# Gates of the first experts: spread over the partitions by DMA instead of by matmul

**Trace summary.** How to read it: one execution, slowest core, us unless ns; L and a number is a source line. 1 busy time by engine, 2 the same in 40 slices (tenths; PEclk the granted TensorE clock), 3 DMA queues, 4 the chain that set the end, 5 groups by cost and what they waited for, 6 DMA issues and landing times.

```text
span 505.7 us, 7301 instructions
## 1 busy us (share of the span) xinstructions
PE 422.3 (83%) x2282; PEld 313.7 (62%) x2282; DVE 343.5 (68%) x942; ACT 270.5 (53%) x627; POOL 261.3 (52%) x299
## 2 busy tenths in 40 slices
PE   4777998789999979968898658687888899888797
PEld 3666786568778635547777425254464698456696
DVE  4777656675986387988988687776755501799943
ACT  1565765646666558534466445355561486254441
POOL 1354889877778749626777566744410000244510
PEclk9797999999999989997999966789995999799889
DMA  8600000000000080000000000300210000000001
GB/s 355 251 1 0 2 0 3 0 0 2 0 2 0 1 295 39 2 1 0 1 1 0 3 1 0 116 1 1 98 69 1 1 1 1 1 0 0 2 1 41
DMA packets 2198, 16.36 MB, mean 32 GB/s; under 512 B 368, under 2 KB 1008, under 8 KB 1264
## 3 DMA queue, kind: packets, MB, share of 16 engines
q1 hardware_dynamic: 2160, 15.90, 8.2%
HBM read 15.38 MB, written 0.52 MB: 31 GB/s over the span
## 4 chain that ended last, share of the span: by engine, by line
PE 37%; DVE 25%; POOL 21%; issue 12%; ACT 3%; DMA 1%; POOLq 0%; DVEq 0%; ACTq 0%
POOL rounded_scores L518 8%; PE banks L900 5%; POOL pair L518 4%; POOL rounded_probsT L518 4%; DVE smax L1950 2%; PE banks L907 2%; PE banks L1042 2%; DVE scores L2069 2%; DVE region L2087 2%; DVE ln_h L1667 2%; PE banks L1195 2%; PE banks L1118 2%; PE banks L1126 2%; DVE ln_stats L1651 2%; DVE rden L2174 1%
## 5 line engine op out<-in xcount | busy, mean ns | idle before, releaser
L422 POOL TENSOR_TENSOR ln_rstd<-ln_var_eps,half_neg 128x2 f32<-128x2 f32 x32 | 22.6, 706 | 115.2 <-DVE ln_var_eps L1656 115.0
L1882 DVE TENSOR_TENSOR scores<-region,banks 128x512 f32<-128x512 f32 x64 | 43.7, 685 | 41.3 <-ACT region L1481 18.3
L1396 ACT ACTIVATE scores<-scores 128x512 f32<-128x512 f32 x48 | 30.3, 632 | 54.2 <-DVE scores L1951 32.0
L1481 ACT ACTIVATE region<-banks 128x512 f32<-128x512 f32 x68 | 40.7, 599 | 34.5 <-PE banks L811 31.3
L518 POOL TENSOR_TENSOR rounded_scores<-scores,rounded_probsT 128x512 fp32r<-128x512 f32 x32 | 42.3, 1324 | 11.1 <-ACT rounded_probsT L1488 11.1
L907 PEld LDWEIGHTS banks<-in_first,scores 128*128 128x128 f32 x192 | 24.8, 149 | 32.4 <-issue 15.2
L1685 DVE SCALAR_TENSOR_TENSOR in_first<-banks,tanh_gain,in_first 128x256 f32<-128x256 f32 x28 | 13.3, 475 | 38.7 <-PE banks L1149 29.4
L907 PE MATMUL banks<-in_first,scores 128*128 128x128 f32 x192 | 31.3, 289 | 7.7 <-ACT scores L1396 4.6
L1488 ACT CAST rounded_probsT<-scores 128x512 fp32r<-128x512 f32 x48 | 29.6, 616 | 9.7 <-DVE scores L1882 9.6
L446 POOL TENSOR_TENSOR scores<-scores 128x192 f32<-128x192 f32 x48 | 29.2, 608 | 8.7 <-ACT scores L1536 3.5
L1315 ACT COPY probsT<-banks 128x512 f32<-128x512 f32 x48 | 28.1, 585 | 8.2 <-PE banks L907 7.5
(11 more groups left out here) (310 smaller groups left out, 1278.6 us busy)
## 6 DMA issues: line engine op xcount, KB each, us to landing
in_moe0a<-p_moe0a SPq DMA_DIRECT2D x1, 2176.0 KB, 12.0
in_moe0b<-p_moe0b SPq DMA_DIRECT2D x1, 2176.0 KB, 16.7
w_high<-p_mixw SPq DMA_DIRECT2D x1, 2048.0 KB, 7.8
in_moe0b<-p_moe2b SPq DMA_DIRECT2D x1, 2048.0 KB, 8.7
in_moe0a<-p_moe2a SPq DMA_DIRECT2D x1, 2048.0 KB, 7.6
w_high<-p_gqa SPq DMA_DIRECT2D x1, 1408.0 KB, 7.1
in_first<-p_first SPq DMA_DIRECT2D x1, 1228.0 KB, 5.4
in_attn<-p_attn SPq DMA_DIRECT2D x1, 993.0 KB, 7.3
```

The costliest lines, as they stand in the source:

```text
L1396: A(S[:, i % 6, :], S[:, i % 6, :], ACT.Exp, scale=1.0 if s == 4 else SCALE[s])\
L1481: A(H1[:, i % 2, :], PS[:, 6 + i % 2, :], ACT.Gelu_apprx_tanh).then_inc(sig["h1"], 1)
L1882: tt(Hg[:, i % 2, :], H1[:, i % 2, :], PS[:, 4 + i % 2, :], ALU.mult).then_inc(sig["hg"], 1)
```

**Old kernel.**

| | before |
|---|---|
| median of 3 runs | 504.83 us |
| profiled execution, its own time | 507.53 us |
| span of that execution in the profile | 505.7 us |
| TensorE matmul busy | 422.3 us (83%) |
| VectorE busy | 343.5 us (68%) |
| ScalarE busy | 270.5 us (53%) |
| GpSimd busy | 261.3 us (52%) |
| packets of DMA, megabytes | 2198, 16.36 |

**Reference program.**

```python
logits = x @ router_weight.T
scores = jax.nn.sigmoid(logits)
_, top_idx = jax.lax.top_k(scores + expert_bias[None, :], K)     # K = 6 of E = 64
top_scores = jnp.take_along_axis(scores, top_idx, axis=1)
probs = top_scores / (jnp.sum(top_scores, axis=-1, keepdims=True) + 1e-20)
...
hmid = jax.nn.gelu(jnp.einsum('ech,ehf->ecf', xs, w1), approximate=True)
y = jnp.einsum('ecf,efh->ech', hmid, w2).reshape(E * CAP, h)
pair_w = jnp.where(valid, probs.reshape(-1)[order], 0.0)
y_pair = y[jnp.minimum(slot, E * CAP - 1)] * pair_w[:, None]
out = jnp.zeros((t, h), x.dtype).at[token_of].add(y_pair)
shared = jax.nn.gelu(x @ sw1.T, approximate=True) @ sw2.T
return (out + shared).reshape(b, s, h)
```

**Patch.** The 64 gates of a token are transposed once, as plain float32 on 64 partitions, instead of as a high and a low part on 128. For each gated step SyncE issues two transfers, each of which reads the 512 gates of one expert from its one partition and writes them to 64 partitions, into one of five slots. A slot is written again when the product that read it is done. The matmul that spread the gates and its matrix are gone. The gelu of a gated step writes back to the bank that it reads, and VectorE multiplies that bank with the slot. Banks 4 to 7 are a ring of four for the first matmuls of a step, where there were two for these and two for the gates.

```diff
-        GG = sb("gates_tok", [P, 4, 2 * E0])
-        gT = sb("gateT", [P, B * T], F32R)
+        GG = sb("gates_tok", [P, 4, E0])
+        gT = sb("gateT", [E0, B * T])
...
+        SPREAD1 = 5
+        Gs, at = carve(0, SPREAD1, 512)
+        H1, at = carve(at, 2, 512)
...
+            for n in range(2 * (STEPS1 - SHARED1)):
+
+                hf, g = divmod(n, STEPS1 - SHARED1)
+                if g == 0:
+                    sp.wait_ge(sig["gT_set"], hf + 1)
+                if n >= SPREAD1:
+                    sp.wait_ge(sig["hg"], n - SPREAD1 + 1)
+                for j in range(2):
+                    e = 2 * g + j
+                    sp.dma_start(Gs[j * HID0:(j + 1) * HID0, n % SPREAD1, :],
+                                 gT[e:e + 1, hf * HALF:(hf + 1) * HALF].unsqueeze(1).broadcast_to([1, HID0, HALF]))\
+                        .then_inc(spread[n % SPREAD1], 16)
...
-                    m = tr(bank(GT1[hf])[:, j * P:(j + 1) * P], GG[:, j, :], ident)
+                    m = tr(bank(GT1[hf])[0:E0, j * P:(j + 1) * P], GG[:, j, :], ident)
...
-                        if i >= 2:
-                            pe.wait_ge(sig["h1"], i - 1)
-                        three(bank(6 + i % 2), w1, m, hThi[:, t], hTlo[:, t], True, True).then_inc(sig["mA"], 1)
+                        if i == 0:
+                            pe.wait_ge(sig["q0_sub"], B)
+                        if i >= 4:
+                            pe.wait_ge(sig["h1"], i - 3) if shared1(i - 4) else pe.wait_ge(sig["hg"], gated1(i - 4))
+                        three(bank(4 + i % 4), w1, m, hThi[:, t], hTlo[:, t], True, True).then_inc(sig["mA"], 1)
                         if i == SHARED1:
                             values24(2)
-                            pe.wait_ge(sig["spread_set"], len(CUT1) - 1)
-                        if m == SHARED1:
-                            pe.wait_ge(sig["gT_set"], hf + 1)
-                        if not shared1(i):
-
-                            if gated1(i) > 2:
-                                pe.wait_ge(sig["hg"], gated1(i - 2))
-                            g = m - SHARED1
-                            mm(bank(4 + i % 2), spread64[:, g * P:(g + 1) * P], gT[:, t], start=True, stop=True)\
-                                .then_inc(sig["mG"], 1)
...
-                    if i >= 2:
-                        act.wait_ge(sig["h_lo"], i - 1) if shared1(i - 2) else act.wait_ge(sig["hg"], gated1(i - 2))
-                    A(H1[:, i % 2, :], PS[:, 6 + i % 2, :], ACT.Gelu_apprx_tanh).then_inc(sig["h1"], 1)
+                    if shared1(i) and i >= STEPS1:
+                        act.wait_ge(sig["h_lo"], i - STEPS1 + 1)
+                    A(H1[:, i % 2, :] if shared1(i) else PS[:, 4 + i % 4, :], PS[:, 4 + i % 4, :],
+                      ACT.Gelu_apprx_tanh).then_inc(sig["h1"], 1)
...
-                g = gT[:, hf * HALF:(hf + 1) * HALF]
-                link(cp(g, PS[:, GT1[hf], :]))
-                tt(g[64:128, :], PS[64:128, GT1[hf], :], g[64:128, :].bitcast(F32), ALU.subtract)\
-                    .then_inc(sig["gT_set"], 1)
+                cp(gT[:, hf * HALF:(hf + 1) * HALF], PS[0:E0, GT1[hf], :]).then_inc(sig["gT_set"], 1)
...
-                        dve.wait_ge(sig["mG"], gated1(i))
-                        tt(Hg[:, i % 2, :], H1[:, i % 2, :], PS[:, 4 + i % 2, :], ALU.mult).then_inc(sig["hg"], 1)
+                        n = gated1(i) - 1
+                        dve.wait_ge(spread[n % SPREAD1], 32 * (n // SPREAD1 + 1))
+                        tt(Hg[:, i % 2, :], PS[:, 4 + i % 4, :], Gs[:, n % SPREAD1, :], ALU.mult).then_inc(sig["hg"], 1)
```

More of the change, by code:

```diff
@@ L34 @@
               ("headmask", H), ("gain", 8)],
-    "attn": [("wp0", C), ("router0", E0), ("ebias0", E0), ("earlier", P), ("half64", E0), ("ctx2", B * 2 * KEYS),
+    "attn": [("wp0", C), ("router0", E0), ("ebias0", E0), ("earlier", P), ("ctx2", B * 2 * KEYS),
              ("wq2", C), ("wk2", C), ("wv2", C), ("wo2", C), ("wq4", C), ("wk4", C), ("wv4", C), ("wo4", C),
@@ L173, in flamingo_blocks @@
         REGION = 5800
-        with nc.sbuf_tensor("spread64", [P, E0 * HID0], F32R) as early:
-            spread64 = early
         region = sb("region", [P, REGION])
@@ L184, in carve @@
             return a, at + n
-        H1, at = carve(E0 * HID0, 2, 512)
+        SPREAD1 = 5
+        Gs, at = carve(0, SPREAD1, 512)
+        H1, at = carve(at, 2, 512)
         Hg = S[:, 2:4, :]
@@ L239, in flamingo_blocks @@
         load_ints = sem("load_ints")
+        spread = [sem(f"spread_{k}") for k in range(SPREAD1)]
+        drop = "qT_unused"
         stored = sem("stored")
-        names = """un_set unT_mm consts ranks_set r1_one half_set gain_set spread_set rows_set ints_cast dve_step pool_step
+        names = """un_set unT_mm consts ranks_set r1_one half_set gain_set  ints_cast dve_step pool_step
             ln_var ln_rstd ln_h ln_T hT hT_hi hT_lo w_hi w_lo h_hi h_lo out_ready resid
@@ L245, in flamingo_blocks @@
             o_tok pv_out oT_mm oT_set q_mm q_set sc_mm sc_max sc_less sc_sub sc_exp sc_sum sc_norm PT_mm PT_set pv_mm
-            r1_mm r1_exp sel_set pos_mm gg_set ggT_mm gT_set mA mG h1 hg hg_used acc_evac
+            r1_mm r1_exp sel_set pos_mm gg_set ggT_mm gT_set mA h1 hg hg_used acc_evac
             ss_set ss_pw l3_mm l3_sub l3_exp g3_set h3_lo w3_hi w3_lo z_even z_odd z_dve z_act z_sum qk_sum v3_set qkT_mm qk_set
@@ L249, in flamingo_blocks @@
             r5_mm r5_sub r5_exp sel5 pos5 d5_set dw5_set xs_mm xs_set pt5_mm pt5_set h5_mm h5_set h5_used
-            y5_mm yt_set y5T_mm y5_set kT6_mm kT6_set vT6_mm vT6_set A6_mm A6_set vo_mm vo_set
+             yt_set y5T_mm y5_set kT6_mm kT6_set vT6_mm vT6_set A6_mm A6_set vo_mm vo_set
             gu_mm silu7 h7_set""".split()
@@ L1397, in units @@
                             .then_inc(sig["sc_exp"], 1)
[L1399 to L1406, removed]
             def ranks():
@@ L1457, in _ @@
             high_weights(2)
-            spread(0)
             attended0_out(0)
             attended0_out(1)
-            spread(1)
             ln_out(0, 2)
             ln_out(0, 3)
-            spread(2)
             ln_out(1, 0)
@@ L1471, in _ @@
             A(sgate[:], w("gates"), ACT.Exp, scale=-1.0).then_inc(sig["sg_exp"], 1)
-            spread(3)
             act.wait_ge(sig["kT_mm"], 1)
@@ L1846, in weigh @@
                         dve.wait_ge(sig["ggT_mm"], hf)
-                    g = GG[:].rearrange("p j (k e) -> p j k e", k=2)
                     pos = PS[:, hf, 256:512].rearrange("p (j e) -> p j e", j=4)
-                    for k in range(2):
-                        m = stt(g[:, :, k, :], pos, float(CAP0), wts[:], ALU.is_lt, ALU.mult)
-                    m.then_inc(sig["gg_set"], 1)
+                    stt(GG[:], pos, float(CAP0), wts[:], ALU.is_lt, ALU.mult).then_inc(sig["gg_set"], 1)
             def gates_out(hf):
                 dve.wait_ge(sig["ggT_mm"], hf + 1)
-                g = gT[:, hf * HALF:(hf + 1) * HALF]
-                link(cp(g, PS[:, GT1[hf], :]))
-                tt(g[64:128, :], PS[64:128, GT1[hf], :], g[64:128, :].bitcast(F32), ALU.subtract)\
-                    .then_inc(sig["gT_set"], 1)
+                cp(gT[:, hf * HALF:(hf + 1) * HALF], PS[0:E0, GT1[hf], :]).then_inc(sig["gT_set"], 1)
             def setup_mix():
@@ L2255, in layout @@
         "router0": f["L0_ffn_router_weight"].T, "ebias0": rows(f["L0_ffn_expert_bias"]),
-        "earlier": (p[:, None] < p).astype(np.float32), "half64": (p[:, None] % E0 == np.arange(E0)).astype(np.float32),
+        "earlier": (p[:, None] < p).astype(np.float32),
         "wq2": f["L1_xattn_w_q"].T, "wk2": f["L1_xattn_w_k"].T, "wv2": f["L1_xattn_w_v"].T, "wo2": f["L1_xattn_w_o"].T,
```

**Predicted.** TensorE was taken to bound the first experts' later steps, with GpSimd nearly as full earlier. Savings of 8.7 us and perhaps 1.5, less 1 for the start, took 504.8 by 9 to about 496 us, range 487 to 540.

**Outcome.** New time over old: 1.776, so slower.

The kernel takes 899.38 us after the change (median of 4 runs, 896.87 to 902.31), against 504.98 us for the kernel before on the same chip (504.05 to 507.19). The ratio is 1.776, with a 95% interval of 1.770 to 1.783. The profiled execution has a span of 896.8 us, where that of before had 505.7.

What follows compares the result with a forecast made beforehand.

Steps and rivals of the forecast that it cites:

- That the traffic lands within a step: In the 64 gated steps, 256 KB in two transfers lands within each step, needing some 170 GB/s; first loads reached 355.
- The rival: In gated steps, reading two neighbouring partitions gives only 22 GB/s: 11.8 us a step, about 1,130 us whole; chance 0.25.
- The prediction's estimate by this rule: For the slow source in gated steps, the skill's ports at 27.2 GB/s would make the whole about 990 us.
- That five slots hide the landing: In the gated steps, five slots hide a transfer's landing of some 2 us, except at the first step.
- The 9 us of gain: First experts' 68 steps: about 38 TensorE-bound save 0.23 us each, 8.7 us; 30 earlier perhaps 1.5; less 1 for start.
- The start: At the first gated step the transfer's landing is not hidden and adds 1 us.

**Why the prediction was wrong.**

**The main cause.** The two transfers of a step read all their 256 KB out of two neighbouring partitions of SBUF, and a group of four neighbours gives 27 to 28 GB/s. With some overlap where one group follows another the mean is 32.7 GB/s, and a step takes 8.01 us on average, where it took 2.00 us. These longer steps are the increase: 378.8 of the 391.1 us between the profiled spans. With the same packets, bytes and destinations read from 64 different partitions the kernel took 502.25 us instead of 899.38.

**That the traffic lands within a step.** The prediction took 170 GB/s as needed and the 355 GB/s of the first loads as the rate to be had. This is the step that failed: the transfers moved 32.7 GB/s. The 355 GB/s are for loads from HBM into 128 partitions; the new transfers are spread wide at the destination only, and here the narrow source set the rate. Read out of 64 partitions they landed in 2.3 us at the median, out of one row of HBM, read as often, in 3.1 us (504.98 us in all, one run), and out of one partition in 15.1 us. With the slow source the DMA engines are shown 8 and 9 tenths busy at 33 GB/s, and in the first loads 8 tenths at 340: that busy share is mostly waiting.

**The rival.** The way to the slower side was named as it came: a source that gives a sixteenth of 355 GB/s, 22 GB/s, 11.8 us a step, about 1,130 us in all. The mechanism was right and its rate too low, 22 GB/s against 27 to 28 from one group of partitions and 32.7 on average. Its chance of 0.25 was too small, and the likeliest case was put on the other branch, for no better reason than that no row of before spoke on it. The range of 487 to 540 us left this branch out.

**Which partitions share.** Taking the source partitions in an order in which neighbouring transfers lie four partitions apart took the time from 899.38 to 642.65 us, and a step from 8.01 to 4.00 us. By the rule in the Trainium skill's "SBUF — State Buffer" (Door 1: The DMA port swizzle), four neighbouring partitions and those 32 further on share one port, and a port gives 27.2 GB/s. The runs agree with the sharing among four neighbours, and the trace of the changed kernel with the rate: in its long steps, 9.68 us on average, the transfers move 27 to 28 GB/s. That partitions 32 further on share the port no run shows. The prediction's estimate by this rule, about 990 us for the whole, came out too long because it priced every step at 27.2 GB/s. Every second step took only 6.40 us, with the transfers out of the next group of four already on their way.

**That five slots hide the landing.** They hide 2.3 us, as the run with 64 source partitions shows, where no product waited for a transfer. With the slow source every one of the 64 products waited, 443.0 us in all: a ring covers latency and not rate. There the transfers landed in 15.1 us at the median, about four times the 4.0 us in which one follows another, so most of this time is waiting behind each other.

**The 9 us of gain.** The mechanism is there, and the term was too large. The forecast took seven matmuls of 0.23 us as the bound of a step and six of them after the change, 1.40 us, in some 38 steps. Its step of before, 1.62 to 1.64 us, holds in the trace from 160 us on, though its rows showed it once, as 1.63. With a wide source the last steps of the experts do take 1.40 us: GpSimd's residues (its subtraction of each step) start at 154.63 and, four steps on, at 160.25 us. But the products as a whole went from 126.1 to 121.4 us in the profiled executions, and the kernel from 505.51 to 502.25 us in the medians, a gain of 3.3 us (interval 0.1% to 1.05%). The two profiled spans are 6.0 us apart, but the profiled execution of before, at 507.53 us, was longer than the median of its kernel. By 100 us next to nothing was gained: 26 products began between 45 and 100 us, as before. Of the 4.7 us, 1.9 came in the last nine steps and 1.9 from the 31st to the 34th product, where the second half of the tokens begins. The chain of the kernel with 64 source partitions, and, for four of its last steps, the bounds and length in us, the busy times of TensorE, its weight loads, VectorE, ScalarE and GpSimd, the granted clock, the DMA share and GB/s:

```profile
150.11 1.30 POOL pair L533
151.44 1.68 POOL rounded_probsT L533
153.12 0.13 issue
153.29 1.29 POOL rounded_scores L533
154.63 1.29 POOL rounded_scores L533
...
160.25 1.29 POOL rounded_scores L533
```

```profile
154.63:160.25 5.62, 5.62 (x25) 4.30 (x24) 2.77 (x4) 4.44 (x9) 5.18 (x4) 1.00 0.81 187
```

In these last steps TensorE is still the bound, busy for 5.62 of 5.62 us, with GpSimd at 5.18. A little earlier some of GpSimd's residues take up to 1.70 us instead of 1.30 (before the change up to 1.62), and there TensorE waits for them, 0.42 us at 149.98 us for one. These longer residues lie in the steps in which VectorE also builds `kblk`, its multiply at 150.62 us for one. They come as well, at 1.66 to 1.70 us, in the run that loads each slot once, when no transfer is on its way, so the traffic does not make them. That the multiply does is read from the trace and was not tested alone.

**The start.** One microsecond was added for the first landing. With 64 source partitions the first product began at 44.5 us, 1.8 us earlier than before: so something ahead of it gave more than the landing took. The smaller transposes and copies of the gates would do that; it was not tested alone. With the source in one partition it began at 53.6.

**Behind the last product** the changed kernel needs 338.3 us, against 333.3 before. The granted clock was 0.50 between 500 and 565 us, as TensorE had mostly waited, and 1.00 in the last steps before the change. With 64 source partitions it is 333.8 us. That the clock makes these 5 us was not tested alone.

**What to carry to other kernels.**

Price a DMA at both ends: count the different partitions that it reads as well as those that it writes, and see whether they are neighbours. A broadcast out of single SBUF partitions in their order ran here at 32.7 GB/s, where a load reached 355. A deeper ring was not tried; it holds more transfers, but the source gives them no faster. Where an engine is freed, look at the next one in the same stretch before counting the whole gain: here GpSimd was at 1.30 us a step, and at up to 1.70 in some, when TensorE went to 1.40, and the 0.23 us a step were had in few of the steps.

**What the runs showed of the hardware.**

- Transfers that read one partition of SBUF 64 times over, into 64 partitions, moved 27 to 28 GB/s while they came out of one group of four neighbouring partitions, and 32.7 GB/s on average with the partitions taken in order. With each transfer's source four partitions on from the last one's, so that eight such places came in turn, they moved 65.5 GB/s.
- The same transfers landed in 2.3 us at the median out of 64 partitions of SBUF, in 3.1 us out of one row of HBM, and in 15.1 us, with several queued, out of one partition.
- The issue of a transfer on SyncE, 0.60 us at the median with a wide source, is held for 4.46 us when the transfers ahead of it are slow, so other work on the same queue would have to wait; that was not tried.
- TensorE's granted clock was 0.50 from 500 to 565 us, the lower of its two levels (1.2 GHz), with TensorE busy for 21.2 of these 65 us; in the same steps before it was 1.00.
